# The last block of every fourth piece as a split product instead of an fp32 product, in a graph layer with an 8192 x 8192 adjacency

**Trace summary.** One profiled execution on the slowest core, in us unless ns is written; L12 is line 12 of the kernel. 1 busy time (PEld: TensorE's weight loads), 2 busy tenths in 40 slices (PEclk: granted clock), 3 DMA queues, 4 the chain that ended last, 5 costly groups with the idle time before them and its releaser, 6 DMA issues.

```text
span 889.5 us, 12153 instructions
## 1 busy us (share of the span) xinstructions
PE 867.1 (97%) x3446; PEld 624.9 (70%) x3446; DVE 752.3 (85%) x681; ACT 559.6 (63%) x606; POOL 775.7 (87%) x326
## 2 busy tenths in 40 slices
PE   6898999999999999999999999999999999999996
PEld 6776776777677777777777777777777777777774
DVE  4886797987989889897988979898897988889793
ACT  5664666666666666666667666656666665666662
POOL 0397989898899999999999998999999899999983
PEclk9999999999999999999999999999999999999999
DMA  9999999999999999999999999999999999999930
GB/s 313 310 326 314 313 336 350 292 344 328 306 363 334 334 314 351 337 327 340 328 341 314 345 334 313 354 320 343 318 351 317 319 347 312 332 345 313 339 127 24
DMA packets 145180, 281.68 MB, mean 317 GB/s; under 512 B 4871, under 2 KB 10126, under 8 KB 145166
## 3 DMA queue, kind: packets, MB, share of 16 engines
q1 hardware_dynamic: 74894, 144.85, 50.3%
q10 hardware_dynamic: 70272, 136.65, 46.4%
HBM read 277.29 MB, written 4.19 MB: 316 GB/s over the span
## 4 chain that ended last, share of the span: by engine, by line
PE 88%; DMA 5%; DVE 3%; POOL 1%; issue 1%; ACT 1%; ACTq 0%; POOLq 0%; SPq 0%; DVEq 0%
PE ps_odd L779 11%; PE ps_even L779 11%; PE ps_odd L784 9%; PE ps_odd L785 9%; PE ps_even L784 9%; PE ps_even L796 9%; PE ps_odd L796 9%; PE ps_even L785 9%; DMA raw<-in_adj 4%; DVE turned L347 2%; POOL low L721 1%; PE ps_r L805 1%; PE ps_z L803 1%; PE ps_r L804 1%; PE ps_r L803 1%
## 5 line engine op out<-in xcount | busy, mean ns | idle before, releaser
L721 POOL TENSOR_TENSOR low<-turned,high 128x1024 fp32r<-128x1024 f32 (+1 forms) x256 | 752.1, 2959 | 97.9 <-ACT high L572 43.7
L347 DVE STREAM_TRANSPOSE turned<-raw 128x2048 f32<-128x2048 f32 x256 | 577.3, 2288 | 104.9 <-DMA raw<-in_adj 97.0
L572 ACT ACTIVATE high<-turned 128x1536 fp32r<-128x1536 f32 x256 | 380.8, 1488 | 265.3 <-POOL low L721 149.7
L784 PE MATMUL ps_even<-high,x_low 128*128 128x512 f32 x384 | 202.2, 527 | 0.6 <-ACT high L572 0.6
L784 PE MATMUL ps_odd<-high,x_low 128*128 128x512 f32 x384 | 201.8, 526 | 0.4 <-ACT high L572 0.4
L785 PE MATMUL ps_even<-high,x_high 128*128 128x512 f32 x384 | 151.3, 394 | 0.0
L785 PE MATMUL ps_odd<-high,x_high 128*128 128x512 f32 x384 | 151.1, 393 | 0.0
L779 PE MATMUL ps_even<-turned,x_whole 128*128 128x512 f32 x256 | 131.8, 596 | 2.9 <-DVE turned L347 2.9
L779 PE MATMUL ps_odd<-turned,x_whole 128*128 128x512 f32 x256 | 130.7, 591 | 0.0
L796 PE MATMUL ps_odd<-low,x_high 128*128 128x512 f32 x384 | 109.2, 392 | 0.8 <-POOL low L721 0.8
L796 PE MATMUL ps_even<-low,x_high 128*128 128x512 f32 x384 | 109.0, 392 | 0.0
(11 more groups left out here) (153 smaller groups left out, 513.1 us busy)
## 6 DMA issues: line engine op xcount, KB each, us to landing
raw<-in_adj SPq DMA_DIRECT2D x126, 1024.0 KB, 12.0
raw<-in_adj ACTq DMA_DIRECT2D x126, 1024.0 KB, 13.7
rows<-in_x SPq DMA_DIRECT2D x16, 256.0 KB, 10.3
out<-work SPq DMA_DIRECT2D x15, 256.0 KB, 10.6
turned<-in_x ACTq DMA_DIRECT2D x4, 512.0 KB, 8.6
turned<-in_x SPq DMA_DIRECT2D x4, 512.0 KB, 10.2
raw<-in_adj SPq DMA_DIRECT2D x4, 512.0 KB, 15.3
raw<-in_adj ACTq DMA_DIRECT2D x4, 512.0 KB, 13.9
```

Source lines behind the costliest of these rows:

```text
L347: nc.vector.transpose(dst, src).then_inc(piece_turned, 1)
L572: nc.scalar.activation(highs[s % HALVES][:, 0:n * ROWS], turned[:, s % RING, 0:n, :].rearrange("p b r -> p (b r)"), ACT.Copy).then_inc(hig ...
L721: nc.gpsimd.tensor_tensor(lows_of[s % HALVES][:, 0:n], turned[:, s % RING, :, :].rearrange("p b r -> p (b r)")[:, 0:n], highs[s % HALVES][ ...
L784: nc.tensor.matmul(ps[:, :], x_block(x_low, s, b), rhs, start=False, stop=False)
```

**Old kernel.**

| | before |
|---|---|
| median of 3 runs | 891.13 us |
| profiled execution, its own time | 891.32 us |
| its span in the trace | 889.5 us |
| TensorE busy (matmuls) | 867.1 us, 97% |
| GpSimd busy | 775.7 us, 87% |
| VectorE busy | 752.3 us, 85% |
| ScalarE busy | 559.6 us, 63% |
| moved by DMA | 281.68 MB, mean 317 GB/s |
| granted TensorE clock, all 40 slices | 9 tenths or more |

**Task.**

```python
agg = adj @ x                                   # adj 8192 x 8192, x 8192 x 128, float32
msg = relu(agg @ W_msg.T + b_msg)
gi, gh = msg @ W_ih.T + b_ih, x @ W_hh.T + b_hh # three gates of 128 each
r = sigmoid(i_r + h_r); z = sigmoid(i_z + h_z)
n = tanh(i_n + r * h_n)
out = layernorm(x + (1 - z) * n + z * x)        # over the 128 features
```

**Change tried.** The fourth block of every fourth piece (s = 3, 7, 11, 15) is split as well: ScalarE rounds four blocks there instead of three, VectorE subtracts the fourth from a PSUM copy of it, and TensorE does three float32r products instead of the fp32 one. The setup splits the matching blocks of x (`x_high_last`, `x_low_last`), and `x_whole` holds the other twelve. `pool_blocks` is as before, so the new remainder is VectorE's. The functions that follow `split_blocks` (`vector_blocks`, `round_high`, `copy_highs`, `lows`, the sizes of `high1` and `low1`) change by its value alone.

```diff
     def split_blocks(s):
-        return SPLIT
+        return PER if s % PER == PER - 1 else SPLIT
...
-        x_whole = sb("x_whole", [P, QUARTERS, PER, D])
+        x_whole = sb("x_whole", [P, QUARTERS, SPLIT, D])
+        x_high_last = sb("x_high_last", [P, QUARTERS, D], f32r)
+        x_low_last = sb("x_low_last", [P, QUARTERS, D], f32r)
...
     # split_low, VectorE
-                    nc.vector.tensor_tensor(x_low[:, s, :], ps[:, 0:SPLIT * D], x_high[:, s, :].bitcast(fp32),
-                                            ALU.subtract).then_inc(x_done, 1)
+                    low = nc.vector.tensor_tensor(x_low[:, s, :], ps[:, 0:SPLIT * D], x_high[:, s, :].bitcast(fp32),
+                                                  ALU.subtract)
+                    if k == PER - 1:
+                        low = nc.vector.tensor_tensor(x_low_last[:, q, :], ps[:, SPLIT * D:],
+                                                      x_high_last[:, q, :].bitcast(fp32), ALU.subtract)
+                    low.then_inc(x_done, 1)
...
     # split_high, ScalarE
-                    nc.scalar.activation(x_whole[:, q, k, :], ps[:, SPLIT * D:], ACT.Copy)
+                    if k == PER - 1:
+                        nc.scalar.activation(x_high_last[:, q, :], ps[:, SPLIT * D:], ACT.Copy)
+                    else:
+                        nc.scalar.activation(x_whole[:, q, k, :], ps[:, SPLIT * D:], ACT.Copy)
...
     # products, TensorE
-                pe.wait_ge(piece_turned, PIECES * t + s + 1)
-                nc.tensor.matmul(ps[:, :], x_whole[:, s // PER, s % PER, :], turned[:, s % RING, SPLIT, :],
-                                 start=start, stop=False)
+                if split_blocks(s) == SPLIT:
+                    pe.wait_ge(piece_turned, PIECES * t + s + 1)
+                    nc.tensor.matmul(ps[:, :], x_whole[:, s // PER, s % PER, :], turned[:, s % RING, SPLIT, :],
+                                     start=start, stop=False)
                 pe.wait_ge(high_done, PIECES * t + s + 1)
                 for b in range(split_blocks(s)):
                     rhs = highs[s % HALVES][:, b * ROWS:(b + 1) * ROWS]
-                    nc.tensor.matmul(ps[:, :], x_block(x_low, s, b), rhs, start=False, stop=False)
-                    last = nc.tensor.matmul(ps[:, :], x_block(x_high, s, b), rhs, start=False, stop=False)
+                    nc.tensor.matmul(ps[:, :], x_block(x_low, x_low_last, s, b), rhs, start=False, stop=False)
+                    last = nc.tensor.matmul(ps[:, :], x_block(x_high, x_high_last, s, b), rhs, start=False, stop=False)
...
     # low_products, TensorE (b now runs to 3 in those pieces)
-                    last = nc.tensor.matmul(ps[:, :], x_block(x_high, s, b),
+                    last = nc.tensor.matmul(ps[:, :], x_block(x_high, x_high_last, s, b),
```

More of the change, by code:

```diff
@@ L321, in split_low @@
                     ps = fold_banks[s % FOLD_BANKS]
+                    q, k = divmod(s, PER)
                     ve.wait_ge(x_high_done, s + 1)
-                    nc.vector.tensor_tensor(x_low[:, s, :], ps[:, 0:SPLIT * D], x_high[:, s, :].bitcast(fp32),
-                                            ALU.subtract).then_inc(x_done, 1)
+                    low = nc.vector.tensor_tensor(x_low[:, s, :], ps[:, 0:SPLIT * D], x_high[:, s, :].bitcast(fp32),
[4 more added lines that the diff above has]
+                    low.then_inc(x_done, 1)
             def turn(t, s, first):
@@ L766, in _, with x_block @@
         def _(pe):
-            def x_block(blocks, s, b):
-                return blocks[:, s, b * D:(b + 1) * D]
+            def x_block(blocks, last, s, b):
+                return last[:, s // PER, :] if b == SPLIT else blocks[:, s, b * D:(b + 1) * D]
             def products(t, s, odd, first):
```

**Estimate beforehand.** The prediction took TensorE, busy all 200 us from 400 to 600 us, to set the pace. From 891.1 us it took 10.9 saved and added 3.5 given back: about 883.7 us, range 879.0 to 898.0 us.

**Effect.** Run time went up by 0.76%.

The changed kernel takes 899.0 us (median of 10 runs, 892.84 to 901.48); the kernel before, run beside it, takes 891.4 us (889.9 to 893.13). The ratio of the means, over 35 executions of the changed kernel, is 1.0076, 95% interval 1.0053 to 1.0099. The forecast was 883.7 us.

The account below looks back on a forecast made before the run.

Parts of the forecast that it names:

- TensorE's saving: On TensorE in every fourth piece, three split products (0.69 us) replace the unsplit one (0.86): 64 x 0.17 = 10.9 us saved.
- ScalarE has the room: ScalarE, busy 128 of 200 us, can take some 70 us more copies and rounding beside the path that sets the end.
- This gives back a third of the gain, and hardly more: Later chunk requests and rounding no longer covered by the unsplit product together cost 3.5 us, as TensorE never lacks transposed pieces.
- the lost cover: In split pieces, the unsplit product's 0.86 us no longer covers ScalarE's rounding; counted within the 3.5 us given back.
- this course: Load and transposition loop becomes the limit: 21 us added minus some 9 us slack, about 903 us; slower side 0.26.
- VectorE "is left some 7% idle": VectorE, busy 175 of 200 us, takes about 10 us more and keeps some 7% idle, nearly all waiting for chunks.

**Why the prediction was wrong.**

**The main cause.** The change made the kernel 0.8% slower (899.0 against 891.4 us) because it put one 0.65 us subtraction of VectorE (the fourth block minus its rounded part) into the loop of load and transposition, once per chunk, while TensorE got faster than this loop. With two chunk buffers, a load is asked for when a chunk's last transposition ends, and VectorE waits for it after turning the other buffer. With that subtraction alone taken out of the changed kernel it took 884.3 us, 14.7 us less. With a quarter of each load left out, the changed kernel, subtraction and all, took 875.8 us and the kernel before 884.9 us: with the loop out of the way the change is worth 9.1 us. The same subtraction done once more in the kernel before made it slower where it lay between a chunk's transpositions (896.3 us) and not where it lay behind them (891.8 us).

**TensorE's saving: right.** The forecast was that three split products (0.69 us) instead of an fp32 one (0.86 us) save 64 x 0.17 = 10.9 us where TensorE sets the end. What a tile needs on TensorE without waits fell from 52.1 to 51.4 us, some 11 us in 16 tiles, and 9.1 us of gain appear when loads are short.

**ScalarE has the room: right.** It got some 60 us more work. With its 64 new PSUM copies left out beside the subtraction, the kernel took 884.96 us, against 884.28 us with them.

**"This gives back a third of the gain, and hardly more": the step that failed.** This is what the later request of the loads and the lost cover of the rounding were to cost together. It was mis-sized: 3.5 us were set down, and 10.9 + 7.6 = 18.5 us were given back (16.7 us by the 9.1 us that the change is worth with short loads). The reason given for the small size was that TensorE never lacked a transposed piece before. But the transposition waited 97.0 us for loads and only 7.6 us for a free ring slot (3.1 and 2.7 us for TensorE, 1.8 us for GpSimd), and 44 of 56 chunks were transposed within 0.3 us of landing. A turn of the loop, two chunks, took 26.1 us with 0.5 us between landing and use, and TensorE needed 26.0 us: the loop had less than 2% to spare, though TensorE was busy all the time. In the changed kernel TensorE needs 25.7 us, and a turn takes 26.3 with 0.4 us between landing and use. The prediction named this course, worked it out to 903 us and gave the slower side 0.26. The weight was too small. The number was near in part by luck: it was 21 us of added loop less 9 us of slack, 12 us, where 7.6 us were measured, and it took the load's part of a turn as fixed, where that became 0.23 us shorter.

**VectorE "is left some 7% idle": true and of no use.** The same 64 x 0.65 us, added to the kernel before behind each chunk's last transposition, left it at 891.8 us (ratio 1.0007, 0.999 to 1.0024). Added between a chunk's transpositions they made it 896.3 us (ratio 1.0076, 1.0047 to 1.0106). The place counts, and not the total. The Trainium skill, page "Perfetto Trace Analysis", section "Identifying the Most-Contended Engine", advises to optimize the engine of highest occupancy, and to judge TensorE by the busy share of its weight loads and not of its matmuls. By that (71% for TensorE, 88% for VectorE, 86% for GpSimd in the changed kernel) VectorE comes first, and the runs agree as far as taking work off it brought 14.7 us; that the same work is free in another place no occupancy shows.

**The lost cover: not a cause by itself; its share beside the subtraction stays open.** The unsplit product covered 0.86 us of the rounding, which itself grew from 1.49 to 1.92 us. How little is left is seen at the last piece of a tile, the 16th. In the changed kernel (VectorE, ScalarE and its queue, TensorE):

```profile
663.78 2.28 DVE L354 STREAM_TRANSPOSE turned<-raw 128x2048 f32<-128x2048 f32 x1
```
```profile
666.22 0.93 ACTq L560 DMA_DIRECT2D raw<-in_adj  x2
667.34 1.92 ACT L582 ACTIVATE high<-turned 128x2048 fp32r<-128x2048 f32 x1 [2.23 <-PE ps_odd L796]
```
```profile
669.31 0.50 PE L795 MATMUL ps_odd<-high,x_low 128*128 128x512 f32 x1 [0.73 <-ACT high L582]
```

and in the kernel before:

```profile
447.82 0.95 ACTq L550 DMA_DIRECT2D raw<-in_adj  x2
448.96 1.49 ACT L572 ACTIVATE high<-turned 128x1536 fp32r<-128x1536 f32 x1 [1.39 <-POOL low L721]
```
```profile
452.83 0.80 PE L784 MATMUL ps_odd<-high,x_low 128*128 128x512 f32 x1
```

Before, the rounding ended at 450.45 us and its first product began at 452.83. In the changed kernel the transposition ends at 666.06, ScalarE issues two loads (0.93 us), rounds, and TensorE has waited 0.73 us when the first product begins. The interval from the first product of the piece before to this product, summed over 15 tiles, is 10.3 us longer in the changed kernel than 15 times the shortest such interval, 2.6 us without the subtraction, and nothing with short loads, both with the long rounding. That is half of the 19.9 us that all steps lose in these tiles. So the late rounding is one way by which a late transposition reaches TensorE. What the lost cover costs once the subtraction is gone is small: the time left is 4 us above the sum's 880.2 us (891.1 - 10.9), and the loads may have a part in that. How much of the 14.7 us the subtraction would cost with the cover kept is not shown: no run had both the subtraction and the cover at TensorE's faster pace.

**What to carry to other kernels.**

When an engine waits for loads that it must itself set free, its idle time is no reserve: with two buffers, work between the first and the last use of a buffer lengthens the loop, and work behind the last use can be free. Before making the busiest engine faster, look at how long a landed load lies before it is used. The length of a turn (buffer free, load, use) doesn't tell, since it is the pace of the run whatever sets that. Here the slack was 0.5 us of 26.1, and most chunks were used within 0.3 us of landing, so a gain on TensorE needed the loop shortened too; with a quarter of each load left out the slack was 1.65 us, and the gain came. The Trainium skill, page "Trainium Kernel Development and Optimization", section "Best Practices", says to double-buffer so that transfers overlap with compute; here they did overlap, and the loop through the two buffers still set the pace of the changed kernel.

**What the runs showed that was not expected.**

The DMA's busy share was 0.98 to 1.02 from 200 to 800 us, in the kernel before, in the changed one and in the one without the subtraction, where loads arrived at 330 to 338 GB/s (and 74 to 97 us of waiting for them was seen), so this share didn't tell that the loop, and not the transfers alone, set the pace. The rates did afterwards: 330 to 332 GB/s in the changed kernel, 334 to 338 with the subtraction left out. Another sign may be the spread: ten runs of the changed kernel lay within 8.6 us (892.84 to 901.48), four of the same kernel with short loads within 0.5 us (875.52 to 876.04). That the time of a load varies from run to run, and only a kernel in which the loop leads shows it, fits this but was not shown.

The same subtraction cost 4.8 us between the medians of the kernel before and 14.7 us in the changed one. Both kernels end near each other with it (896.3 and 899.0 us) and apart without it (891.4 and 884.3 us), as when one loop limits both. The one trace of the kernel before with the subtraction doubled doesn't show that, as TensorE is busy 599.99 of the 600 us from 200 to 800 in it; so this stays a guess, and the 2.7 us between them stay open.
